# Heads, transposes and convolution by halves of a block in the last pass of a centre-smoothing 1x1 convolution

### Which function is being tuned?

```python
sim = einsum('bchw,nc->bnhw', l2_normalize(features, axis=1), l2_normalize(centroids, axis=1))
mask = one_hot(argmax(sim, axis=1), N, axis=1)
sum_x = einsum('bnhw,bchw->bnc', mask, features)
count = sum(mask, axis=(2, 3))[:, :, None]
cent = sum_x / maximum(count, 1.0)
delta = einsum('bnhw,bnc->bchw', mask, cent) - features
alpha = exp(-mean(square(delta), axis=1, keepdims=True))
x = features + alpha * delta
out = relu(einsum('bchw,oc->bohw', x, fc_w[:, :, 0, 0]) + fc_b[None, :, None, None])
```

### What was edited?

In the tail, yt_ps is used as two halves of 256 pixels, each with both channel groups. TensorE transposes the first half once two tiles are blended, then the second; the heads and the rests are one operation for each half instead of one for each channel group; the convolution is 12 matmuls of 256 columns for each half. ScalarE does the first half's heads, then both relus of the block before, then the second half's heads. The first block of the tail still waits for the whole blend. The diff, cut to its core:

```diff
@@ -96,6 +96,8 @@
         hot = x_hi[:, :, :].rearrange("p t c -> p (t c)")[0:N, 0:PIX]
         parts = x_lo[0:N, 0:2, :]
         pick_ps = (xt_ps[:, 0, :], xt_ps[:, 2, :])
+
+        yt_half = yt_ps[:, :, :].rearrange("p k n -> p (k n)").rearrange("p (h k n) -> p h k n", h=2, k=KC)
         w_ps = conv_ps[:, 0, :].rearrange("p (k c) -> p k c", k=KC)
 
         s_const = sem("s_const")
@@ -242,6 +244,18 @@
             n = nth(b, j, u) - BLEND
             return 2 * n - (TOTAL - BLEND) + half + 1 if tail(b, j, u) else done(n)
 
+        def y_done(n, half):
+
+            return 2 * n - (TOTAL - BLEND) + half + 1
+
+        def halved(half):
+
+            return slice(half * PIX // 2, (half + 1) * PIX // 2)
+
+        def entry(b, j, u):
+
+            return tail(b, j, u) and isinstance(j, int) and j == 0 and u == 0
+
         def before(b, j, u):
 
             if u:
@@ -369,18 +383,30 @@
             act.wait_ge(s_setup_pe, 2)
             nc.scalar.activation(w_hi[:, :, :], w_ps, ACT.Copy).then_inc(s_setup_act, 1)
 
+            def heads(b, j, u, half):
+
+                n = nth(b, j, u) - CONV
+                act.wait_ge(s_conv, done(n - 1, OC) if entry(b, j, u) else done(n - 1, OC) - 1 + half)
+                act.wait_ge(s_yt, done(n, KC) - 1 + half)
+                nc.scalar.activation(y_hi[:, :, halved(half)], yt_half[:, half], ACT.Copy).then_inc(s_y_hi, 1)
+
             def step(b, j, u):
                 i = nth(b, j, u)
+                halves = live(b, j, u, CONV) and tail(b, j, u)
+                if halves:
+                    heads(b, j, u, 0)
                 if live(b, j, u, STORE):
                     n = i - STORE
 
                     if behind(b, j, u, STORE + 2):
                         act.wait_ge(s_store[u % 2], landed((b * GROUPS + j) * 2 + u // 2 - STORE // 2 - 1))
                     for o in range(OC):
-                        act.wait_ge(s_conv, done(n, OC) - OC + o + 1)
+                        act.wait_ge(s_conv, done(n, OC) if tail(b, j, u) else done(n, OC) - OC + o + 1)
                         nc.scalar.activation(result[:, u % 2, o], conv_ps[:, o], ACT.Relu,
                                              bias=bias[:, o:o + 1]).then_inc(s_result, 1)
-                if live(b, j, u, CONV):
+                if halves:
+                    heads(b, j, u, 1)
+                elif live(b, j, u, CONV):
                     n = i - CONV
                     if behind(b, j, u, CONV + 1):
                         act.wait_ge(s_conv, done(n - 1, OC))
@@ -406,7 +432,9 @@
                             nc.scalar.activation(square[:, t], blend[:, (u + 2) % U, t], ACT.Square,
                                                  accum_out=distance[:, u % 2, t:t + 1]).then_inc(s_dist, 1)
                         act.wait_ge(s_dist, done(n, T) - T + part.stop)
-                        if half == 0 and behind(b, j, u, BLEND + 2):
+                        if half == 0 and tail(b, j, u) and not entry(b, j, u):
+                            act.wait_ge(s_y, y_done(n - 2, 1))
+                        elif half == 0 and behind(b, j, u, BLEND + 2):
                             act.wait_ge(s_y, done(n - 2))
                         nc.scalar.activation(alpha[:, u % 2, part], distance[:, u % 2, part], ACT.Exp,
                                              scale=-1.0 / C).then_inc(s_alpha, 1)
@@ -490,9 +518,14 @@
 
                     if live(b, j, u, 0):
                         dve.wait_ge(s_index, done(i - 1))
-                    if behind(b, j, u, CONV + 1):
+                    if behind(b, j, u, CONV + 1) and not tail(b, j, u):
                         dve.wait_ge(s_conv, done(n - 1, OC))
-                    for k in range(KC):
+                    for half in range(2 if tail(b, j, u) else 0):
+                        dve.wait_ge(s_conv, done(n - 1, OC) if entry(b, j, u) else done(n - 1, OC) - 1 + half)
+                        dve.wait_ge(s_y_hi, done(n, KC) - 1 + half)
+                        nc.vector.tensor_tensor(y_lo[:, :, halved(half)], yt_half[:, half],
+                                                y_hi[:, :, halved(half)].bitcast(FP32), ALU.subtract).then_inc(s_y_lo, 1)
+                    for k in range(0 if tail(b, j, u) else KC):
                         dve.wait_ge(s_y_hi, done(n, KC) - KC + k + 1)
                         nc.vector.tensor_tensor(y_lo[:, k], yt_ps[:, k], y_hi[:, k].bitcast(FP32),
                                                 ALU.subtract).then_inc(s_y_lo, 1)
@@ -530,6 +563,8 @@
                             dve.wait_ge(s_alpha, alpha_done(b, j, u, 1))
                         last = nc.vector.scalar_tensor_tensor(blend[:, slot, t], blend[:, slot, t], alpha[:, u % 2, t:t + 1],
                                                               place[:, t], ALU.mult, ALU.add)
+                        if t == T // 2 - 1 and tail(b, j, u):
+                            last.then_inc(s_y, 1)
                     last.then_inc(s_y, 1)
                 if closes(b, j, u) and tail(b, j, u):
                     dve.wait_ge(s_part, 1)
@@ -575,6 +610,36 @@
                         pe.wait_ge(s_centre, b)
                     add_to_sums(i - 1, first)
 
+            def convolve(n):
+                for k in range(KC):
+                    pe.wait_ge(s_y_hi, done(n, KC) - KC + k + 1)
+                    for o in range(OC):
+                        for w in (w_hi, w_lo):
+                            nc.tensor.matmul(conv_ps[:, o], w[:, k, o * P:(o + 1) * P], y_hi[:, k],
+                                             start=(k == 0 and w is w_hi), stop=False)
+                for k in range(KC):
+                    pe.wait_ge(s_y_lo, done(n, KC) - KC + k + 1)
+                    for o in range(OC):
+                        last = nc.tensor.matmul(conv_ps[:, o], w_hi[:, k, o * P:(o + 1) * P], y_lo[:, k],
+                                                start=False, stop=(k == KC - 1))
+                        if k == KC - 1:
+                            last.then_inc(s_conv, 1)
+
+            def convolve_half(n, half):
+                part = halved(half)
+                pe.wait_ge(s_y_hi, done(n, KC) - 1 + half)
+                for k in range(KC):
+                    for o in range(OC):
+                        for w in (w_hi, w_lo):
+                            nc.tensor.matmul(conv_ps[:, o, part], w[:, k, o * P:(o + 1) * P], y_hi[:, k, part],
+                                             start=(k == 0 and w is w_hi), stop=False)
+                pe.wait_ge(s_y_lo, done(n, KC) - 1 + half)
+                for k in range(KC):
+                    for o in range(OC):
+                        last = nc.tensor.matmul(conv_ps[:, o, part], w_hi[:, k, o * P:(o + 1) * P], y_lo[:, k, part],
+                                                start=False, stop=(k == KC - 1))
+                last.then_inc(s_conv, 1)
+
             def pick(b, j, u):
 
                 pe.wait_ge(s_part, 2)
@@ -609,14 +674,24 @@
                     turn(j)
                 if live(b, j, u, CONV):
                     n = i - CONV
-                    pe.wait_ge(s_y, done(n))
+                    halves = tail(b, j, u)
+                    if not halves or entry(b, j, u):
+                        pe.wait_ge(s_y, done(n))
 
                     if behind(b, j, u, CONV + 1):
                         pe.wait_ge(s_y_lo, done(n - 1, KC))
                     else:
 
                         pe.wait_ge(s_lo, done(i - 2))
-                    for k in range(KC):
+                    for half in range(2 if halves else 0):
+                        if not entry(b, j, u):
+                            pe.wait_ge(s_y, y_done(n, half))
+                        for k in range(KC):
+                            for t in range(T // 2):
+                                last = nc.tensor.transpose(yt_half[:, half, k, t * P:(t + 1) * P],
+                                                           blend[:, (u + 1) % U, half * T // 2 + t, k * P:(k + 1) * P], ident[:, :])
+                        last.then_inc(s_yt, 1)
+                    for k in range(0 if halves else KC):
                         for t in range(T):
                             last = nc.tensor.transpose(yt_ps[:, k, t * P:(t + 1) * P], blend[:, (u + 1) % U, t, k * P:(k + 1) * P],
                                                        ident[:, :])
@@ -661,19 +736,11 @@
                     else:
                         pe.wait_ge(s_setup_act, 3)
                         pe.wait_ge(s_setup_dve, 9)
-                    for k in range(KC):
-                        pe.wait_ge(s_y_hi, done(n, KC) - KC + k + 1)
-                        for o in range(OC):
-                            for w in (w_hi, w_lo):
-                                nc.tensor.matmul(conv_ps[:, o], w[:, k, o * P:(o + 1) * P], y_hi[:, k],
-                                                 start=(k == 0 and w is w_hi), stop=False)
-                    for k in range(KC):
```

(11 more changed lines are left out.)

### Where does the old version spend its time?

How to read it: one execution, slowest core, us unless ns; L and a number is a source line. 1 busy time by engine, 2 the same in 40 slices (tenths; PEclk the granted TensorE clock), 3 DMA queues, 4 the chain that set the end, 5 groups by cost and what they waited for, 6 DMA issues and landing times.

```text
span 3811.0 us, 95152 instructions
## 1 busy us (share of the span) xinstructions
PE 3768.6 (99%) x26742; PEld 3431.7 (90%) x26742; DVE 3636.3 (95%) x9299; ACT 3134.6 (82%) x8259; POOL 2235.2 (59%) x2539
## 2 busy tenths in 40 slices
PE   9899999999999999999999999999999999999988
PEld 9899999999999999999999999999999999999966
DVE  7899999999999999999999999999999999999987
ACT  5688888888888888888888888888888888888888
POOL 0465666656666565666656666566665656656554
PEclk9999999999999999999999999999999999999999
DMA  5566766667666666666667666676666666666654
GB/s 152 158 217 207 222 216 218 218 211 222 215 216 215 214 220 216 217 218 215 219 206 226 215 216 218 210 223 217 218 218 211 221 215 216 215 214 221 215 168 164
DMA packets 376728, 803.24 MB, mean 211 GB/s; under 512 B 49200, under 2 KB 49792, under 8 KB 376704
## 3 DMA queue, kind: packets, MB, share of 16 engines
q1 hardware_dynamic: 279168, 537.28, 46.1%
q0 software_dynamic: 97536, 265.68, 20.3%
HBM read 533.02 MB, written 269.75 MB: 211 GB/s over the span
## 4 chain that ended last, share of the span: by engine, by line
PE 91%; ACT 2%; DVE 2%; issue 1%; DMA 0%; DVEq 0%; POOL 0%; ACTq 0%; POOLq 0%
PE conv_ps L668 23%; PE sim_bank L633 22%; PE conv_ps L673 12%; PE yt_ps L621 11%; PE xt_ps L651 11%; PE sum_bank L564 6%; PE sum_bank L566 6%; ACT square L406 1%; DVE blend L531 1%; ACT y_hi L389 1%; DVE found L513 0%; DMA blend<-centre_table,rows 0%; ACT alpha L411 0%; DVE top L509 0%; ACT result L381 0%
## 5 line engine op out<-in xcount | busy, mean ns | idle before, releaser
L351 POOL DMA_INDIRECT blend<-centre_table,rows x1923 | 1882.2, 979 | 551.8 <-issue 529.0
L633 PE MATMUL sim_bank<-class_t,stage 128*128 128x80 f32 x7792 | 934.1, 273 | 0.9 <-DVE class_t L457 0.5
L633 PEld LDWEIGHTS sim_bank<-class_t,stage 128*128 128x128 f32 x7792 | 911.8, 192 | 1.9 <-issue 0.8
L531 DVE SCALAR_TENSOR_TENSOR blend<-blend,alpha,image 128x256 f32<-128x256 f32 x2048 | 856.8, 476 | 17.6 <-ACT alpha L411 17.6
L668 PE MATMUL conv_ps<-y_hi,w_hi 128*128 128x512 f32 x2048 | 858.4, 419 | 9.1 <-ACT y_hi L389 9.1
L406 ACT ACTIVATE square<-blend 128x256 bf16<-128x256 f32 x2048 | 831.1, 427 | 14.8 <-DVE blend L487 13.6
L381 ACT ACTIVATE result<-conv_ps,bias 128x512 f32<-128x512 f32 x1024 | 648.6, 685 | 231.6 <-PE conv_ps L673 231.5
L668 PE MATMUL conv_ps<-y_hi,w_lo 128*128 128x512 f32 x2048 | 810.1, 396 | 0.0
L423 ACT ACTIVATE image<-xt_ps 128x1024 f32 (+1 forms) x495 | 508.1, 1026 | 339.6 <-PE xt_ps L651 338.1
L497 DVE TENSOR_TENSOR y_lo<-yt_ps,y_hi 128x512 fp32r<-128x512 f32 x1024 | 658.8, 685 | 12.7 <-ACT y_hi L389 12.6
L472 DVE TENSOR_TENSOR x_lo<-xt_ps,x_hi 128x1024 fp32r<-128x1024 f32 x495 | 606.0, 1224 | 35.0 <-ACT x_hi L427 14.2
(11 more groups left out here) (81 smaller groups left out, 4031.7 us busy)
## 6 DMA issues: line engine op xcount, KB each, us to landing
out_dram<-result SPq DMA_DIRECT2D x512, 512.0 KB
stage<-in_x_dram SPq DMA_DIRECT2D x496, 512.0 KB, 4.7
blend<-centre_table,rows POOLq DMA_INDIRECT x1923, 3.6
blend<-in_x_dram SPq DMA_DIRECT2D x16, 512.0 KB, 3.7
blend<-centre_table,index POOLq DMA_INDIRECT x93, 2.8
centre_table<-centre POOLq DMA_DIRECT2D x16, 80.0 KB, 2.0
blend<-in_L_conv_fc_w_dram SPq DMA_DIRECT2D x1, 256.0 KB, 4.2
blend<-in_L_conv_centroids_dram SPq DMA_DIRECT2D x1, 80.0 KB, 2.0
```

Source lines behind the costliest of these rows:

```text
L351: pool.indirect_dma_start(blend[:, u, t, :], None, table, bass.IndirectOffsetOnAxis(place[:, t:t + 1], 0)).then_inc(s_gather[u], 16)
L531: last = nc.vector.scalar_tensor_tensor(blend[:, slot, t], blend[:, slot, t], alpha[:, u % 2, t:t + 1], place[:, t], ALU.mult, ALU.add)
L633: last = nc.tensor.matmul(sim_of(b, j, u)[:, t, :], stage_of(b, u)[:, k, t * P:(t + 1) * P], class_t[:, k, :], start=(k == 0), stop=(k == ...
```

### What were the times without the change?

| what | value |
|---|---|
| time, median of 3 runs (lowest to highest) | 3811.75 us (3808.35 to 3813.41) |
| profiled execution: its own time, its span | 3812.82 us, 3811.0 us |
| PE, DVE, ACT, POOL busy | 99%, 95%, 82%, 59% of the span |
| 3700 to 3750 us: PE, DVE, ACT, POOL busy | 44.16, 42.38, 43.27, 28.41 of 50 us |
| granted TensorE clock in 3700 to 3750 us | 1.00 |
| mean of a matmul of 256 columns (L566) | 280 ns |
| mean of a matmul of 512 columns (L673) | 395 ns |

### What did the forecast say?

The prediction took the tail's block-to-block loop as the bound: +22 us from the relu chain and +10 from mask turns made +32, taken as +28 for possible absorption, giving 3840 us, range 3825 to 3853.

### Did it help?

The kernel now needs 0.92% more time.

The changed kernel takes 3846.01 us (median of 6 runs, 3845.01 to 3850.23) against 3811.04 us for the kernel before in the same session (6 runs, 3808.06 to 3814.45). The ratio is 1.0092 with a 95% interval of 1.0081 to 1.0102: slower by 35 us. The time lies inside the range of the prediction, 6 us above its point.

A forecast was written before the change was run, and what follows sets the result against it.

The forecast's parts named there:

- this chain: Tail: transposes, first heads, relus and convolution, formerly side by side, follow one another; 5.68 us against 5.04, +22 us over 35 blocks.
- the new cycle: Tail block: convolution's end 0.1, transposes to head 0.69, head 0.5, relus 1.27, handover 0.06, convolution 3.06; 5.68 us.
- Smaller matmuls cost nothing: Tail convolution on TensorE: matmuls of 256 columns start about 0.12 us apart, half of the 0.235 us between those of 512.
- The cycle to compare with: Tail of the kernel before: one block's turn of the loop, transposes at 3704.54 to transposes at 3709.58, takes 5.04 us.
- The turn: TensorE's mask turn, once in four tail blocks: comes some 1.3 us later than its cost today; 8 turns are +10 us.
- The blend: Tail, VectorE: the blend now ends about 0.9 us after the convolution, as the squares start later against it.
- the turn's delay: Tail's mask turns: some of their delay may be absorbed, so the sum of +32 us was taken as +28.
- The other side of the prediction: Tail: early transposes shrink the cycle to the busiest engine's 4.4 to 4.5 us, 3797 us; faster by over 0.2%: chance 0.08.

### Why was the prediction right, and where its terms were off?

**The main cause: the relus stand in the chain from one convolution to the next.** The changed kernel is 35 us slower (3846.01 against 3811.04 us) because ScalarE now copies the first heads of a block before it does the relus of the block before. These heads need transposes that TensorE does after the previous convolution, and the new convolution waits for both relus, since the one PSUM tile it writes must have been read. The relus, which once ran beside the wait for the blend and the transposes, now follow transposes and first heads. The convolution stands idle for 1.50 us in each block until the relus end. Three measurements show the cause. With both relus put back ahead of the heads and everything else of the change kept, the kernel took 3812.72 us (ratio to the kernel before 1.0006, 0.9997 to 1.0016). With the old uncut kernel and only the relus moved between the heads, it took 3857.78 us. With each relu of the changed kernel on half its pixels, the pair was 0.43 us shorter, each block took 0.43 us less, and the kernel 3829.18 us. The prediction named this chain.

**The cycle.** The prediction put the new cycle, from one convolution through transposes, first heads and relus to the next, at 5.68 us. In the trace the relus start at 3717.08 and, one block later, at 3722.83: 5.75 us. The convolution of 24 matmuls in it takes 3.13 us (3718.48 to 3721.61), 0.07 us longer than that of 12, which took 3.06. From its end to the next one's start it is 2.62 us as forecast, though not term by term: 0.08 us to the transposes (3721.69), 0.64 to the first heads (forecast 0.69), 0.50 to the relus, and 1.40 to the next convolution (3724.23; forecast 1.33, as the handover from the relus takes 0.14 us and not 0.06).

**Smaller matmuls cost nothing.** This step of the prediction is right to within that 0.07 us: matmuls of 256 columns start 0.12 us apart, those of 512 columns 0.235 us apart. With the relus ahead of both heads again, the cut kernel is as fast as the uncut one (ratio 1.0006, at most 1.0016), so the cut's cost, less whatever the earlier transposes give back, is at most 0.16% of the time.

**The cycle to compare with was mis-sized.** The prediction set 5.68 us against 5.04, a distance between two transposes. The ordinary cycle before, from heads to heads, was 4.95 us (3700.28 to 3705.23); 5.04 was the longer distance that comes once in four blocks, ahead of the mask's turn. The ordinary block lost 0.80 us (5.75 - 4.95), not 0.64.

**The turn was mis-sized the other way.** Once in four blocks TensorE also turns the class mask, behind the whole blend. The prediction had that cost 1.3 us more than before. Over four ordinary cycles the stretch of four was 0.93 us longer before (20.73 - 4 x 4.95) and 1.45 us longer after (24.45 - 4 x 5.75): 0.5 us more, not 1.3. The blend, said to end 0.9 us after the convolution, ends 0.39 us after it (3709.05 against 3708.66), because the squares start 0.22 us after the convolution's start (3705.75 against 3705.53). The mechanism stood: with the mask made ahead of the blend the kernel took 3840.07 us, and four blocks 23.67 us instead of 24.45. The two errors cancel: 0.64 + 10/35 and 0.80 + 0.52/4 are both 0.93 us a block. That the sum met the measured cycle so closely is luck.

**Nothing of the turn's delay was absorbed.** The prediction took 4 us off its sum of 32 us, for a part of the turn's delay that other waits might cover. The traces give 0.93 us x 35 = 32.6 us, so the 4 us should have stayed. The remaining 2.4 of the 35 us lie outside the even stretches and weren't isolated. Stretches at TensorE's lower clock are a candidate: in the profiled run, which at 3850.23 us was the slowest of the six, the second tail block's convolution took 5.5 us (3637.11 to 3642.58) instead of 3.1, and a later block's cycle, from heads at 3814.39 to heads at 3821.64, was 7.25 us long instead of 5.75.

**The early transposes gave nothing over the kernel before.** The other side of the prediction let the cycle shrink to the busiest engine's 4.4 to 4.5 us (3797 us in all). That needed the heads to profit from transposes that start 0.5 us earlier. They don't, in either order: between the heads the relus hold up the convolution, and ahead of the heads they hold up the heads. Only with the relus between the heads did the early start count: the uncut kernel in that order needed 25.18 us for four blocks, the cut one 24.45. In the cut kernel with the relus ahead of both heads, the transposes started 0.07 us after the convolution's end, and the heads still came 1.25 us after it, as ScalarE was at the relus until then. The relus themselves start later there than in the kernel before, 0.09 us after the convolution's end instead of 0.19 us ahead of it, since both now wait for the whole convolution.

### What carries over to other kernels?

When an engine's queue is reordered, follow the loop that passes through a buffer held once: here the convolution's PSUM tile makes relu of block n-1 a step on the way to convolution n, so what itself waits for TensorE's next work lengthens the loop when it stands in front of that relu. Finer pieces help only if the engine that takes them is free when they arrive; look at what it is doing at that moment before counting the earlier start as a gain. And compare a new cycle with the mean over a whole period of marks (20.73 us for four blocks), not with one distance picked from the timeline.

### What did the runs show of the hardware?

Half the columns took more than half the time on ScalarE: a relu from PSUM with a bias lasted 687 ns on 128x512 and 472 ns on 128x256 (mean of 8 each), so 256 columns fewer saved 215 ns. These are the groups by line of four blocks of the change and of the run with half relus:

```profile
L405 ACT ACTIVATE result<-conv_ps,bias 128x512 f32<-128x512 f32 x8 | 5.0, 687 | 0.0
```

```profile
L406 ACT ACTIVATE result<-conv_ps,bias 128x256 f32<-128x256 f32 x8 | 3.3, 472 | 0.0
```

The Trainium skill, in "ScalarE: Activation LUTs", section "What ACT_TABLE_LOAD costs", puts an ACTIVATE with a pointer as bias at about 280 ns and 0.833 ns for each element of a partition, which is 706 and 493 ns by an estimate from that page; the traces are 20 ns below both, and their difference of 215 ns agrees with its 213.

TensorE's clock fell to the lower level in the tail of the profiled runs. The changed kernel by stretches of 5 us (stretch, length, busy time of PE, PEld, DVE, ACT and POOL with the number of instructions, granted clock, DMA share, GB/s):

```profile
3630.00:3635.00 5.00, 1.92 (x10) 1.66 (x9) 3.64 (x7) 1.51 (x8) 2.86 (x4) 0.72 0.17 48
3635.00:3640.00 5.00, 3.95 (x18) 3.55 (x18) 2.62 (x5) 4.63 (x15) 3.78 (x5) 0.50 0.58 184
3640.00:3645.00 5.00, 3.70 (x23) 3.46 (x21) 2.51 (x5) 1.74 (x5) 3.80 (x4) 0.76 0.35 106
```

Here 0.50 is 1.2 GHz, half of 2.4. Ahead of it TensorE had done nothing for 3.08 us, waiting for the mask at the entry of the tail. In the kernel before it had waited 3.19 us at the same place, and the clock was back sooner:

```profile
3630.00:3635.00 5.00, 3.75 (x15) 3.16 (x16) 3.46 (x7) 2.36 (x7) 3.94 (x5) 0.66 0.50 161
3635.00:3640.00 5.00, 4.54 (x25) 3.50 (x24) 4.15 (x9) 4.80 (x16) 3.78 (x5) 1.00 0.45 143
```

At the lower level the matmuls of 256 columns started 0.21 us apart instead of 0.12. A second fall came in the profiled run of the change at about 3816 us, after the same waits of 1.50 us as in every block, and in the blocks around it there was none; what set it off stays open.

The Trainium skill, in "TensorE: Matmul & The Clock Gate", section "What's actually happening", says that a gate passes part or all of the pulses according to how busy TensorE has lately been. The falls after 3.08 and 3.19 us without work at the entry, to 0.50 and 0.66 in the stretches shown, agree with it. Whether the clock accounts for a part of the 35 us was not tested by a run of its own.
